# Causal linear attention as running sums of per-token outer products, in place of masked scores and head states

## The edit

A tile of 128 tokens is handled by itself, tokens on the partitions. One matmul makes q, k and v (`project_tile`). ScalarE makes relu(-x), relu(x), the copy of v beside a column of ones, and exp(-relu(-x)). GpSimd adds these to the feature map and forms the outer product of phi(k) and (v, 1) of every token: 16 x 8 x 9 = 1152 columns. TensorE sums them over the tokens in PSUM with a triangular matrix `upto`; ahead of the next tile of the same batch, the other triangle `beyond` of the old tile is added, so that PSUM holds the running sum. Two batches go in turn, each in three banks. VectorE multiplies PSUM by phi(q) (`weigh`), reduces over the 8 channels (`add_up`) and divides. In `mix(1)` the output is turned directly from `mixed`, without the copies of `stage`. The loops over chunks are written out. The diff, cut to its core:

```diff
-PARTS = 2
-PART = P // PARTS
-OCTS, OCT = 2, 8
 VD = HD + 1
+HV = HD * VD
+STREAMS = 2
+LIN_BANKS = ((0, 6), (6, 12), (12, 16))
...
+def linear_tile(n):
+    own = n % (STREAMS * KT)
+    stream, t = own % STREAMS, own // STREAMS
+    return stream, t, (n // (STREAMS * KT) * STREAMS + stream) * KT + t
...
-        qm = [part(HEADS * P).rearrange("p (h n) -> p h n", h=HEADS) for c in range(BT)]
-        v_pad = [part(BT * HEADS * VPAD).rearrange("p (c h v) -> p c h v", c=BT, h=HEADS) for b in range(2)]
-        k_tok = [part(BLOCK) for b in range(2)]
-        state = [sb(f"state{p}", [P, HEADS, VD]) for p in range(2)]
-        state_mid = sb("state_mid", [P, HEADS, VD])
-        state_add = sb("state_add", [P, PARTS, HEADS, VD])
+        kv = [part(HEADS * HV) for n in range(4)]
+        weighed = [part(HEADS * HV) for n in range(2)]
+        phi = [part(2 * D) for n in range(4)]
+        below, above, low_exp = ([part(2 * D) for n in range(2)] for _ in range(3))
+        v_one = sb("v_one", [P, 4, HEADS, VD])
+        l_sum = [sb(f"l_sum{p}", [P, HEADS, VD]) for p in range(2)]
...
-            def mask_queries(b, k):
-                for c in range(BT):
-                    C = 2 * BT * b + BT * k + c
-                    if c == 0:
-                        pool.wait_ge(phi[0].sem, phi[0].done(2 * b + k))
-                    pool.wait_ge(l_scored.sem, l_scored.done(OCTS * (C - BT) + OCTS - 1))
-                    nc.gpsimd.tensor_tensor(qm[c],
-                                            blk_d[k][:, c * P:(c + 1) * P].unsqueeze(1).to_broadcast([P, HEADS, P]),
-                                            head_of16[:, :, 0].unsqueeze(2).to_broadcast([P, HEADS, P]),
-                                            ALU.mult).then_inc(qm_ready.sem, 1)
-            with pool.Fori(0, BATCH) as b:
-                for k in range(2):
-                    mask_queries(b, k)
+            def outer_products(n):
+                p, r = n % 2, n % 4
+                pool.wait_ge(low_ready.sem, low_ready.done(n))
+                pool.wait_ge(cum_read.sem, cum_read.done(n - 4))
+                nc.gpsimd.tensor_tensor(phi[r], low_exp[p], above[p], ALU.add).then_inc(phi_ready.sem, 1)
+                pool.wait_ge(phi_ready.sem, phi_ready.done(n))
+                pool.wait_ge(cum_made.sem, cum_made.done(n - 2))
+                nc.gpsimd.tensor_tensor(
+                    kv[r].rearrange("p (h i j) -> p h i j", h=HEADS, i=HD),
+                    phi[r][:, D:2 * D].rearrange("p (h i) -> p h i", h=HEADS).unsqueeze(3).to_broadcast([P, HEADS, HD, VD]),
+                    v_one[:, r, :, :].unsqueeze(2).to_broadcast([P, HEADS, HD, VD]), ALU.mult).then_inc(kv_ready.sem, 1)
+            for n in range(TILES):
+                outer_products(n)
...
-                        pe.wait_ge(staged[l].sem, staged[l].done(g))
+                        if l:
+                            pe.wait_ge(lmix_ready.sem, lmix_ready.done(TILES - 1))
+                        else:
+                            pe.wait_ge(staged.sem, staged.done(g))
                         if j:
                             pe.wait_ge(turn_out[l].sem, turn_out[l].done(g - SET))
-                        turn_block(banks[p], mix_b[p]).then_inc(turned[l].sem, 1)
+                        turn_block(banks[p], mixed[:, g * BLOCK:(g + 1) * BLOCK] if l else mix_b[p]).then_inc(turned[l].sem, 1)
...
-            def linear_scores(k, c, s):
-                for part in range(PARTS):
-                    at = slice(part * PART, (part + 1) * PART)
-                    last = mm(banks[2 + s][at, :], o_rows[k][:, c * P + part * PART:c * P + (part + 1) * PART],
-                              qm[c][:, OCT * s:OCT * (s + 1), at], start=True, stop=True)
-                last.then_inc(l_scored.sem, 1)
...
+            def project_tile(n):
+                C = linear_tile(n)[2]
+                pe.wait_ge(qkv_read.sem, qkv_read.done(n - 2))
+                mm(banks[6 + n % 2][:, 0:3 * D], xT_all[:, C * P:(C + 1) * P], wqkv_s[:, :], start=True, stop=True)\
+                    .then_inc(qkv_made.sem, 1)
+            def add_products(n, sums, begin=False):
+                stream = linear_tile(n)[0]
+                for k, (h0, h1) in enumerate(LIN_BANKS):
+                    last = mm(banks[3 * stream + k][:, 0:(h1 - h0) * HV], sums[:, :], kv[n % 4][:, h0 * HV:h1 * HV],
+                              start=begin, stop=True, skip_group_check=True)
+                return last
+            def cumulate(n):
+                t = linear_tile(n)[1]
+                pe.wait_ge(cum_read.sem, cum_read.done(n - 2))
+                if t:
+                    add_products(n - STREAMS, beyond)
+                pe.wait_ge(kv_ready.sem, kv_ready.done(n))
+                add_products(n, upto, t == 0).then_inc(cum_made.sem, 1)
             pe.wait_ge(x2T_kept.sem, x2T_kept.done(BLOCKS - 1))
-            project_qk(0, 0)
-            pe.wait_ge(qm_ready.sem, qm_ready.done(0))
-            project_kv(0, 0)
-            for s in range(OCTS):
-                linear_scores(0, 0, s)
-            with pe.Fori(0, BATCH - 1) as b:
-                linear_batch(b, True)
-            linear_batch(BATCH - 1, False)
-            pe.wait_ge(lmix_ready.sem, lmix_ready.done(KT * BATCH - 1))
+            project_tile(0)
+            project_tile(1)
+            for n in range(TILES):
+                cumulate(n)
+                if n + 2 < TILES:
+                    project_tile(n + 2)
+            pe.wait_ge(cum_read.sem, cum_read.done(TILES - 1))
...
+            def features(n):
+                p, own = n % 2, banks[6 + n % 2]
+                act.wait_ge(qkv_made.sem, qkv_made.done(n))
+                nc.scalar.activation(below[p], own[:, 0:2 * D], ACT.Relu, scale=-1.0).then_inc(below_ready.sem, 1)
+                act.wait_ge(phi_ready.sem, phi_ready.done(n - 2))
+                nc.scalar.activation(above[p], own[:, 0:2 * D], ACT.Relu)
+                act.wait_ge(kv_ready.sem, kv_ready.done(n - 4))
+                copy(v_one[:, n % 4, :, 0:HD], own[:, 2 * D:3 * D].rearrange("p (h d) -> p h d", h=HEADS))\
+                    .then_inc(qkv_read.sem, 1)
+                act.wait_ge(below_ready.sem, below_ready.done(n))
+                nc.scalar.activation(low_exp[p], below[p], ACT.Exp, scale=-1.0).then_inc(low_ready.sem, 1)
+            act.wait_ge(const_step, CONSTS)
+            for n in range(TILES):
+                features(n)
...
-                for step in (stage, set_norms, set_logits):
+                for step in (set_norms, set_logits) if l else (stage, set_norms, set_logits):
...
-            def mask_scores(C, s):
-                n = OCTS * C + s
-                dve.wait_ge(l_scored.sem, l_scored.done(n))
-                dve.wait_ge(l_av.sem, l_av.reuse(n))
-                tt(lin_a[s].rearrange("p (h q) -> p h q", h=OCT), banks[2 + s].rearrange("p (h q) -> p h q", h=OCT),
-                   upto[:, :].unsqueeze(1).to_broadcast([P, OCT, PART]), ALU.mult).then_inc(masked.sem, 1)
...
+            def weigh(n):
+                stream = linear_tile(n)[0]
+                dve.wait_ge(cum_made.sem, cum_made.done(n))
+                for k, (h0, h1) in enumerate(LIN_BANKS):
+                    own = banks[3 * stream + k][:, 0:(h1 - h0) * HV].rearrange("p (h i j) -> p h j i", h=h1 - h0, i=HD)
+                    last = tt(weighed[n % 2][:, h0 * HV:h1 * HV].rearrange("p (h j i) -> p h j i", h=h1 - h0, j=VD), own,
+                              phi[n % 4][:, h0 * HD:h1 * HD].rearrange("p (h i) -> p h i", h=h1 - h0)
+                              .unsqueeze(2).to_broadcast([P, h1 - h0, VD, HD]), ALU.mult)
+                last.then_inc(cum_read.sem, 1)
+            def add_up(n):
+                dve.wait_ge(cum_read.sem, cum_read.done(n))
+                nc.vector.tensor_reduce(l_sum[n % 2][:, :, :].rearrange("p h j -> p (h j)").unsqueeze(2),
+                                        weighed[n % 2].rearrange("p (c i) -> p c i", i=HD), AX.X, ALU.add)\
+                    .then_inc(sum_ready.sem, 1)
+            def denominators(n):
+                dve.wait_ge(sum_ready.sem, sum_ready.done(n))
+                ts(l_den[n % 2][:, :], l_sum[n % 2][:, :, HD], LIN_EPS, None, ALU.add).then_inc(den_ready.sem, 1)
+            def reciprocals(n):
+                dve.wait_ge(den_ready.sem, den_ready.done(n))
+                nc.vector.reciprocal(l_rec[n % 2][:, :], l_den[n % 2][:, :]).then_inc(rec_ready.sem, 1)
+            def normalize(n):
+                C = linear_tile(n)[2]
+                dve.wait_ge(rec_ready.sem, rec_ready.done(n))
+                tt(mixed[:, C * P:(C + 1) * P].rearrange("p (h d) -> p h d", h=HEADS), l_sum[n % 2][:, :, 0:HD],
+                   l_rec[n % 2][:, :].unsqueeze(2).to_broadcast([P, HEADS, HD]), ALU.mult).then_inc(lmix_ready.sem, 1)
+            for n in range(TILES + 1):
+                if n:
+                    denominators(n - 1)
+                if n < TILES:
```

(202 more changed lines are left out.)

## What the kernel has to compute

```python
def _feature_map(x):
    return jax.nn.elu(x) + 1.0
qkv = x @ W_qkv
q, k, v = jnp.split(qkv, 3, axis=-1)
q, k, v = (to_heads(q), to_heads(k), to_heads(v))
phi_q = _feature_map(q)
phi_k = _feature_map(k)
k_cum = jnp.cumsum(phi_k, axis=2)
kv = jnp.einsum('bhsi,bhsj->bhsij', phi_k, v)
kv_cum = jnp.cumsum(kv, axis=2)
numer = jnp.einsum('bhsi,bhsij->bhsj', phi_q, kv_cum)
denom = jnp.einsum('bhsi,bhsi->bhs', phi_q, k_cum) + EPS
attn_out = numer / denom[..., None]
```

## Baseline

| | |
|---|---|
| median of three runs | 1641.65 us (1637.62 to 1642.67) |
| the profiled execution's own time | 1636.35 us |
| its span | 1634.6 us |
| PE (TensorE) busy | 1326.9 us, 81% |
| DVE (VectorE) busy | 1105.7 us, 68% |
| ACT (ScalarE) busy | 842.2 us, 52% |
| POOL (GpSimd) busy | 374.6 us, 23% |
| POOL's spreading of the queries, L701 | 32 operations of 128x2048, 116.7 us |
| PE values by masked scores, L998, in 940 to 1220 us | 24.0 us, mean 225 ns |
| PE scores, L985, in 940 to 1220 us | 58.4 us, mean 620 ns |

### Its profile

One profiled execution on the slowest core, in us unless ns is written; L12 is line 12 of the kernel. 1 busy time (PEld: TensorE's weight loads), 2 busy tenths in 40 slices (PEclk: granted clock), 3 DMA queues, 4 the chain that ended last, 5 costly groups with the idle time before them and its releaser, 6 DMA issues.

```text
span 1634.6 us, 35766 instructions
## 1 busy us (share of the span) xinstructions
PE 1326.9 (81%) x11992; PEld 665.0 (41%) x11993; DVE 1105.7 (68%) x2115; ACT 842.2 (52%) x1284; POOL 374.6 (23%) x318
## 2 busy tenths in 40 slices
PE   6379998998999899979750993799989899699893
PEld 3012222222222222222340882455546643588861
DVE  7699998998999799964460446678786630244447
ACT  5038887887788688858620453211112544245441
POOL 5100000000000000110206342646451047444420
PEclk9569999999999899989955996799999699799996
DMA  5200000000000000481101124000000011122242
GB/s 174 78 20 21 21 20 11 18 18 20 21 21 21 21 21 21 93 225 38 52 6 50 53 58 181 1 2 0 0 1 2 1 33 49 47 58 58 58 116 71
DMA packets 54720, 72.83 MB, mean 45 GB/s; under 512 B 8428, under 2 KB 42220, under 8 KB 54104
## 3 DMA queue, kind: packets, MB, share of 16 engines
q1 hardware_dynamic: 45288, 50.12, 9.6%
q0 software_dynamic: 8464, 20.96, 4.8%
q10 hardware_dynamic: 864, 0.26, 0.1%
HBM read 41.66 MB, written 29.34 MB: 43 GB/s over the span
## 4 chain that ended last, share of the span: by engine, by line
PE 48%; DVE 15%; ACT 11%; issue 11%; DMA 7%; POOL 6%; SPq 1%; DVEq 1%; ACTq 1%; POOLq 0%
PE sums L774 11%; ACT xa L1166 9%; PE pair L796 6%; DVE arena L1354 6%; PE pair L744 6%; POOL sorted_rows L662 6%; DMA routed_outputs<-arena,home 4%; PE pair L916 4%; PE pair L985 4%; PE pair L927 2%; PE turn L1015 2%; PE sums L1004 2%; PE pair L1073 1%; DVE arena L1423 1%; PE pair L998 1%
## 5 line engine op out<-in xcount | busy, mean ns | idle before, releaser
L1354 DVE TENSOR_REDUCE arena<-pair 128x2 f32<-128x1024 f32 x512 | 606.7, 1219 | 81.4 <-PE pair L744 67.5
L1166 ACT ACTIVATE xa<-pair 128x1024 f32<-128x1024 f32 x512 | 519.7, 1021 | 142.3 <-PE pair L796 132.9
L774 PE MATMUL sums<-xa,arena 128*32 128x256 f32 x4096 | 333.1, 398 | 13.8 <-ACT o_rows L1121 9.6
L744 PE MATMUL pair<-arena 48*128 48x512 bf16 x1024 | 210.1, 408 | 58.2 <-DMA arena<-split_parts 19.9
L1228 ACT ACTIVATE arena<-pair,arena 128x128 f32<-128x128 f32 x440 | 125.4, 368 | 197.2 <-PE pair L916 196.0
L796 PE MATMUL pair<-arena 50*128 50x512 bf16 x1024 | 203.8, 395 | 22.3 <-DMA arena<-max_store 9.9
L599 POOL COPY arena<-v_all 128x256 f32 (+1 forms) x16 | 6.3, 400 | 622.2 <-PE sums L774 622.2
L774 PEld LDWEIGHTS sums<-xa,arena 128*32 128x32 f32 x4096 | 81.4, 109 | 163.4 <-issue 149.4
L916 PE MATMUL pair<-arena 128*128 128x128 f32 x880 | 129.1, 292 | 22.9 <-DVE arena L1568 17.4
L670 POOL DMA_INDIRECT routed_outputs<-arena,home x110 | 106.2, 966 | 164.1 <-DVE arena L1572 160.9
L796 PEld LDWEIGHTS pair<-arena 50*128 50x128 bf16 x1024 | 49.3, 93 | 228.7 <-issue 134.5
(11 more groups left out here) (215 smaller groups left out, 1491.8 us busy)
## 6 DMA issues: line engine op xcount, KB each, us to landing
arena<-sorted_rows SPq DMA_DIRECT2D x112, 64.5 KB
sorted_rows<-xb POOLq DMA_DIRECT2D x4, 1548.0 KB, 18.7
arena<-split_parts SPq DMA_DIRECT2D x64, 96.0 KB
arena<-routed_outputs SPq DMA_DIRECT2D x24, 256.0 KB, 3.6
w_s<-in_w SPq DMA_DIRECT2D x2, 2064.0 KB, 10.7
arena<-split_parts SPq DMA_DIRECT2D x64, 64.0 KB
w_s<-in_w SPq DMA_DIRECT2D x2, 2048.0 KB, 15.9
split_parts<-xa SPq DMA_DIRECT2D x8, 384.0 KB, 3.4
```

The costliest lines, as they stand in the source:

```text
L744: last = mm(pairs[pair][:, u, :], q_rows[r][at, t, m * P:(m + 1) * P], k_rows[r][at, t, half * BLOCK:(half + 1) * BLOCK], start=True, stop ...
L774: last = mm(sums_bank[VPAD * h:VPAD * (h + 1), cols], v_quad[r][:, kt, h, :], probs[:, (2 * a + t) % 4, u, cols], start=kt == 0 and part = ...
L1166: nc.scalar.activation(probs[:, (2 * a + t) % 4, :, :].rearrange("p u n -> p (u n)"), pairs[score_pair(first, 2 * a + t)][:, :, :].rearran ...
L1354: nc.vector.tensor_reduce(half_max[r][:, m, 2 * t:2 * t + 2, half:half + 1], pairs[pair][:, :, :], AX.X, ALU.max)\
```

## Expected

TensorE was taken to set the pace: 160 us of matmuls, about 7 us before and 4 us after made a 171 us stage against 228.7. The 58 us gained, less a few us of waits, left 55: 1587 us, range 1572 to 1612.

## On the chip

The edit saved 5.0% of the run time.

The kernel after takes 1558.09 us, the median of four runs (1554.92 to 1559.09), against 1642.16 us before, there too the median of four: 84.1 us less. The ratio over these runs is 0.9496, with a 95% interval of 0.9474 to 0.9517. The profiled execution of after took 1558.10 us, that of before 1636.35 us; the two traces account for 78.3 us.

The account below looks back on a forecast made before the run.

Parts of the forecast that it names:

- reserve for waits: Linear attention stage: a few us of waits taken off the summed gain of 58 us, leaving 55 us.
- VectorE just hidden: New stage: VectorE, standing behind half an outer product on average, takes 4.6 us a tile, below TensorE's 5 us.
- TensorE's 160 us: New stage: 32 projections, 32 `upto` and 28 `beyond` triangles take 150 us, 160 us at a clock of 0.94.
- 0.07 us of overhead to each matmul: TensorE in the new stage: estimated cost per matmul besides columns, giving 0.7 us a projection, 2.1 us a triangle.
- The start of 7 us: Stage start: about 7 us before TensorE's counted matmuls, for the first projection, features and outer product.
- VectorE's tail of 4 us: Stage end: 4 us of VectorE work after TensorE's matmuls.
- 2.1 us by the old rate: GpSimd's outer product: 1152 columns take 2.1 us a tile, from 3.65 us for 2048 columns.
- the fear that rows of nine elements with two broadcasts would run at a quarter of that rate: GpSimd's outer product sets the pace at 8.8 us a tile, giving 1706 us; chance of slower 0.05.
- put at 3.6 us: VectorE per tile: 1.5 us weighing 1152 columns, 1.3 reducing, 0.8 dividing, 3.6 us in all.
- said to add nothing to speak of: Copies of `stage`: claimed to add nothing to speak of to the gain; no size given.

## Looking back

### Why the prediction was wrong

The direction and the mechanism were right: the linear attention lies alone on the path, and all but 1.4 us of what the two traces show came off it. The size was not. The forecast was 1587 us (1572 to 1612); it came out at 1558.1 us, 29 us lower. Of these, 22 us lie in the stage (a forecast of 173.7 us with its reserve for waits, against 151.3), 1.4 us in the output projection behind it, and the last 6 us are the gap between the old kernel's profiled execution and its median.

**The main cause of the measured outcome.** The linear attention went from 228.7 to 151.3 us, and TensorE's own work set the pace of most of it before and of nearly all of it after. When the old kernel had nearly all of GpSimd's spreading of the queries taken out, its stage fell to 203.7 us with TensorE busy for 103.6 of 104 us. So 25 us of the gain, a third, are the old kernel's disturbance by GpSimd: idle time of TensorE and a granted clock of 0.92 in place of 1.00. Of the other 52 us, 8 are a shorter start and 45 are work. That old form started its first masking 15.3 us after the stage began (5.1 us of it TensorE's wait for the first spreading, which was left in) and then took 5.9 us a tile (188.4 us for 32); the new one starts its triangles after 7.6 us and takes 4.5 us a tile (143.7 for 32, the last VectorE work included). Scores, values, transposes and state products, with projections that made k twice, cost more of TensorE's time than two triangles of 1152 columns and one projection of 384.

**What sets the pace after.** The prediction said TensorE, with VectorE just hidden. VectorE was busy for 40.0 of 40 us, which looks like the opposite. With GpSimd's outer products cut to one head, VectorE fell to 30.3 of 40 us and GpSimd to 9.4, and the stage took 149.1 us in place of 151.3; with the second triangle left out of TensorE's work the stage fell by 23 us. It is TensorE. VectorE's record of `normalize`, the division (1.73 us, against 0.33 us beside the small outer products), is mostly a wait.

**The step that failed: TensorE's 160 us.** The prediction put TensorE's matmuls in the new stage, 32 projections and 60 triangles, at 160 us. From its first triangle to the end of its last it took 139.9 us. Two errors made up the 20 us.

- The prediction charged 0.07 us of overhead to each matmul, and the trace shows none. The 0.07 us come out of a row of four matmuls of 256 columns that lasted 1.99 us, when the whole of it is divided by four: 0.50 us, where 256 columns at the rate measured here make 0.43. But a row ends with the recorded end of its last matmul, and that tail comes once in a row, not once in a matmul, and lies over the start of the next row. In the new kernel's trace, three matmuls of 1152 columns in all have a row of 2.10 us, but the next row starts after 1.93 us.
**The smaller terms.** The start of 7 us was 7.6, VectorE's tail of 4 us was 3.8. GpSimd's outer product, 2.1 us by the old rate, took 2.22 us; the fear that rows of nine elements with two broadcasts would run at a quarter of that rate fell with it. VectorE's `weigh`, reduction and division, put at 3.6 us, took 3.1 us where nothing disturbed them (3.06 us from one `weigh` to the next with the second triangle left out). Another 3 us had been held back for waits; the waits for outer products inside the stage came to about 2 us, of which one of 1.70 us stands where the first two batches end. The copies of `stage` were said to add nothing to speak of. The stretch they stood in became 1.4 us shorter, but at an equal clock of 0.74 it took 14.4 us with them and 14.2 without, so most of the 1.4 us was clock.

**What is left.** The stage and `mix(1)` account for the 78.3 us between the two profiled executions. The medians differ by 84.1 us, because the profiled execution of the old kernel was 5.8 us quicker than its median. That part isn't settled; in the six profiles of this study the stage began between 1026.8 and 1033.5 us, though the code ahead of it was the same but for a few constants, so a few us of scatter lie there.

**What the rearrangement owes to its order.** With one batch after the other in place of two in turn, the same work took 1603.4 us and the stage 192.3 us: tile after tile TensorE waited for VectorE to read the banks, 0.93 us in the middle of the stage and 33.1 us in all. Two batches in turn are worth 41 us, half of the gain; the prediction counted TensorE's work without a gap and named no price for it.

### What to carry to other kernels

Cost a run of matmuls by the distance between starts, never by the length of a merged row divided by its count: the row's tail comes once. When two engines are both busy all the time, look whether one of them has operations much longer than their undisturbed length; that one is waiting, and taking work out of the other shows it. A running sum kept in PSUM can have TensorE wait for its reader in each step, as it did here with one sum at a time; a second, independent sum took the turn in between and hid the wait.

### What the runs showed of the hardware

- A VectorE operation with two SBUF operands waited until the GpSimd operation in progress ended, and the wait was recorded as its busy time: `normalize` took 0.28 us undisturbed, 1.73 us at the median in the new kernel, and 2.23 us with one batch after the other, where it starts 0.13 us behind the start of the 2.22 us outer product. The Trainium skill, page "SBUF — State Buffer", section "SBUF: two separate sides", says that such an operation and a GpSimd one that reads SBUF hold a shared pair of ports one at a time, for a whole instruction; the traces agree. The three multiplications of `weigh`, with one operand in PSUM, took 1.47 to 1.49 us in every run, and the reduction of 1152 elements 1.30 us; neither was lengthened.
- The first denominator of the new kernel, a scalar addition from SBUF to SBUF, took 2.05 us beside 0.16 us later. It too ended with a GpSimd operation (at 1043.96 and 1043.94 us). One SBUF operand was thus enough for it, which was not expected. It was not enough for the reciprocal or the reduction: with the second triangle left out, both began while an outer product ran (1096.15 to 1098.37 us) and took their usual 0.24 and 1.31 us.
- GpSimd's rate hardly depended on the form: 3.64 us for 2048 elements in long rows (1.78 ns each), 2.22 us for 1152 in rows of nine with two broadcasts (1.93 ns each).
